# A GNN and mixture-of-experts kernel: capping and rounding the scatter places on GpSimd, not on VectorE

## The chip, the cores and the metric

One Trainium2 chip, one NeuronCore. The metric is the device time of one execution of the whole kernel, in microseconds (us), lower being better. All activations are float32.

## What is computed

A graph layer of two sparse products with batch normalisation, then a mixture-of-experts layer, both residual. The part that the change touches is the first sparse product, `agg[d] += w * h[s]` over the edges:

```python
def _spmm_plus_eye(rows, cols, vals, X):
    msgs = vals[:, None] * X[cols]
    agg = jax.ops.segment_sum(msgs, rows, num_segments=N)
    return agg + X
...
x = x + _L0_gnn_ref(_layernorm(x, axis=-1), src, dst, edge_weight, ...)
x = x + _L0_ffn_ref(_layernorm(x, axis=-1)[None], ...)[0]
```

There are N = 12,500 nodes of F = 256 features and E = 212,500 edges, given in the order of their second end.

## The kernel before

**Stages.** A first stage builds one message row of F + 4 = 260 floats for every edge and scatters it to `msgd` in HBM, at a place that sorts the messages by block of 125 source nodes. A second stage (line 1350 onwards) reads `msgd` block by block and sums the messages with matrix products; a third gathers rows back for the second sparse product; the expert layer runs beside that. A flag at the end of the first stage (`dve_verdict`, L1120 to L1180) lets every engine go on (`branch`, L2357): the second stage's first load of `msgd` starts only then.

**The first stage** works on G2 = 108 groups of 1,968 edges. Pairs of groups (NK = 54) share the counting of the edges' blocks. For each group g:

- VectorE (`dve_messages`, L835) turns counts into places and then into one-hot matrices: `dve_place` (L776: L784, L787, L791, L794, L797), `dve_sums` (L705) and `dve_slots` (L757) in one group of a pair, `dve_counts` (L722) and `dve_cells` (L737) in the other.
- TensorE gathers each edge's values with these one-hot matrices into `psum[1]` (`pe_place`, L874).
- VectorE's `dve_record` (L802) takes the result out of `psum[1]`: L812 and L814 fill the last four floats of the message rows in `msg[g % 3]`; L815 sums the pieces of the 16 rows' places into `idf[g]` (128 partitions x 5 floats), and, after a wait for L815's completion, L817 takes the minimum of the first four with `RMAX`, adds the constant `iota4` and writes them as int32 to `idxI[g % 4]`. L812, L814 and L817 raise `recd`, three per group.
- TensorE expands the node rows of the window (`pe_expand`, L899) into PSUM; ScalarE scales them into the message rows (`scale`, L970, L978; 16 per group).
- GpSimd (`pool_messages`, L1002) splits a node window for group g + 2 into a high and a low part (`split`, L1007 and L1009), waits for `recd` at 3(g + 1), and issues four scatters (L1029), each of 128 partitions x 4 rows, with `idxI` as the places. Scatter t of group g also waits for ScalarE's rows (`evc`) and for scatters of group g - 1 to have landed (`scat`): t = 0 for its t = 0 and 1, t = 1 for 2, t = 2 and 3 for 3.

**What sets the order.** Each engine runs one hand-written list, with semaphores between the engines. Three message buffers `msg` close a ring: `dve_record` of group g waits until all four scatters of group g - 3 have landed (L809). SyncE loads block numbers (`load_blocks`, L498, one load per pair), node windows (L1047) and fills the ends of the blocks (L1051); a node window waits for the split three groups earlier.

Of the kernel before, what the change touches and what calls it, by code (L numbers as in the profile page):

```python
# [9 lines left out]
ALU = mybir.AluOpType  # L10
ACT = mybir.ActivationFunctionType
AX = mybir.AxisListType
# [35 lines left out]
G2 = 108  # L48
# [6 lines left out]
RMAX = PADN + (NB - 1) * STRIDE + KC * P  # L55
# [5 lines left out]
VC = P + 4  # L61
# [152 lines left out]
def build(nc, x, src, dst, ew, W1, W2, gamma, beta, rw, w1, b1, w2, b2, out, force=None):  # L214
# [13 lines left out]
    with ExitStack() as ctx:  # L228
# [3 lines left out]
        def sem(name):  # L232
            return ctx.enter_context(nc.semaphore(name))
# [68 lines left out]
        cut = Cut(tabT)  # L302
# [20 lines left out]
        iota4 = cut(4)  # L323
# [8 lines left out]
        idf = [idfA[:, 5 * g:5 * g + 5] for g in range(G2)]  # L332
# [3 lines left out]
        loopD = winR[1][0:G2 // 2, :].rearrange("p (h n) -> p h n", h=2)  # L336
        loopI = winR[2][0:G2 // 2, 0:2].bitcast(I32)
        idxI = [cut(4).bitcast(I32) for i in range(4)]
        cut.at = 3 * P
        cum = cut(NG, NB)  # L340
        gb = cut(NG, NB)
# [41 lines left out]
        cut = Cut(X0)  # L383
# [27 lines left out]
        ld_sb = [sem(f"ld_sb{k}") for k in range(3)]  # L411
        ld_w = [sem(f"ld_w{k}") for k in range(3)]
        nrr, trir, bcd, rhsr, selr, slt, spr, prm = (sem(n) for n in ("nrr", "trir", "bcd", "rhsr", "selr", "slt", "spr", "prm"))
        recd, dlc, dlt, dtc, bcr, dtd, exq, evc, wsl = (sem(n) for n in ("recd", "dlc", "dlt", "dtc", "bcr", "dtd", "exq", "evc", "wsl"))
        msgz, fillm = sem("msgz"), sem("fillm")
        scat = [sem(f"scat{t}") for t in range(4)]
# [385 lines left out]
        def dve_record(e, own, g):  # L802

            q = psum[1][:, 0:VC]
            M = msg[g % 3].rearrange("p (t r k) -> p r t k", r=4, k=RW)
            if g < 3:
                e.wait_ge(msgz, g + 1)
            else:
                for t in range(4):  # L809
                    e.wait_ge(scat[t], 16 * (g - 2))  # L810
            e.wait_ge(dtc, g + 1)
            e.tensor_tensor(M[:, :, :, F:F + 2], q[:, 0:64].rearrange("p (v r t) -> p r t v", r=4, t=4)[:, :, :, 0:4:3],  # L812
                            r0z[:, 2 * g:2 * g + 2].rearrange("p (o u k) -> p o u k", o=1, u=1).broadcast_to([P, 4, 4, 2]), ALU.add).then_inc(recd, 1)
            e.tensor_reduce(M[:, :, :, F + 2:F + 3], q[:, 64:112].rearrange("p (v r t) -> p r t v", r=4, t=4), AX.X, ALU.add).then_inc(recd, 1)  # L814
            own.done(e.tensor_reduce(idf[g], q[:, 112:VC].rearrange("p (v t) -> p t v", t=5), AX.X, ALU.add))  # L815
            e.wait_ge(own.s, own.n)
            e.scalar_tensor_tensor(idxI[g % 4], idf[g][:, 0:4], float(RMAX), iota4, ALU.min, ALU.add).then_inc(recd, 1)  # L817

        def dve_rank(e, own, k):
            dve_sums(e, own, k)  # L820
# [181 lines left out]
        def pool_messages(e):  # L1002
            def split(g):
                e.wait_ge(ld_w[g % 3], 16 * (g // 3 + 1))
                if g >= 3:
                    e.wait_ge(exq, 8 * (g - 2))
                e.tensor_copy(winH[g % 3][:, :], winR[g % 3][:, :]).then_inc(wsl, 1)  # L1007
                e.wait_ge(wsl, 2 * g + 1)
                e.tensor_tensor(winL[g % 3][:, :], winR[g % 3][:, :], winH[g % 3][:, :].bitcast(F32), ALU.subtract).then_inc(wsl, 1)  # L1009
            h1_stored(e)  # L1010
            for k in range(3):
                e.memset(msg[k].rearrange("p (t k) -> p t k", k=RW)[:, :, F + 3], 0.0).then_inc(msgz, 1)
            split(0)
            split(1)
            for g in range(G2):
                if g + 2 < G2:
                    split(g + 2)
                e.wait_ge(recd, 3 * (g + 1))
                if g == 0:
                    e.wait_ge(fillm, 16 * NDUMP)  # L1020
                if g == GFILL:
                    e.wait_ge(fillm, 16 * (NDUMP + NB))
                for t in range(4):
                    e.wait_ge(evc, 16 * g + 4 * t + 4)
                    if g:
                        last = 3 if g == G2 - 1 else min(t + 1, 3)
                        for u in range(0 if t == 0 else last, last + 1):
                            e.wait_ge(scat[u], 16 * g)
                    e.indirect_dma_start(msgd, bass.IndirectOffsetOnAxis(ap=idxI[g % 4][:, t:t + 1], axis=0),  # L1029
                                         msg[g % 3][:, t * 4 * RW:(t + 1) * 4 * RW], None).then_inc(scat[t], 16)  # L1030
            e.wait_ge(vio, 2)
            for k in range(2):
                e.indirect_dma_start(loopd[k], bass.IndirectOffsetOnAxis(ap=loopI[:, k:k + 1], axis=0), loopD[:, k, :], None).then_inc(scat[k], 16)
# [86 lines left out]
        def dve_verdict(e, own):  # L1120

            def ready():
                e.wait_ge(own.s, own.n)

            def worst(col, of, limit, op=ALU.max, beyond=ALU.is_gt):
                own.done(e.tensor_reduce(vtmp, of, AX.X, op))
                ready()
                own.done(e.tensor_scalar(viol[0:NB, col:col + 1], vtmp, float(limit), None, beyond))
                ready()
            e.wait_ge(wsl, 2 * G2)  # L1130
            own.done(e.tensor_copy(loopC.rearrange("p (h j) -> p h j", h=2), idfA.rearrange("p (j h t) -> p h j t", h=2, t=5)[:, :, :, 4]))
            ready()
            e.tensor_copy(loopR.rearrange("p (h j) -> p h j", h=2), r0z.rearrange("p (j h k) -> p h j k", h=2, k=2)[:, :, :, 0]).then_inc(vio, 1)
            worst(2, ceT, 2048)
            own.done(e.tensor_tensor(tmpv, base[:, 1:G2 + 1], base[:, 0:G2], ALU.subtract))
            ready()
            worst(3, tmpv, 255)
            e.wait_ge(vsum, 1)
            q = psum[1][0:G2 // 2, :].rearrange("p (t h n) -> p t h n", t=2, h=2)
            own.done(e.tensor_copy(loopD, q[:, 0, :, :]))  # L1140
            ready()
            e.tensor_scalar(loopI, q[:, 1, :, 0], -64.0, None, ALU.add).then_inc(vio, 1)
            own.done(e.tensor_tensor(tmpv[:, 0:G2 - 2], ceT[:, 0:G2 - 2], cbT[:, 1:G2 - 1], ALU.subtract))
            ready()
            worst(4, tmpv[:, 0:G2 - 2], 4 * 129)
            worst(5, base[:, G2:G2 + 1], KC * P - 3)
            worst(6, base[:, G2:G2 + 1], FROW, ALU.min, ALU.is_lt)
            starts = r0z[0:1, :].rearrange("p (g k) -> p g k", k=2)[:, :, 0]
            own.done(e.tensor_tensor(tmpv[0:1, 0:G2 - 2], starts[:, 2:G2], starts[:, 0:G2 - 2], ALU.subtract))
            ready()  # L1150
            own.done(e.tensor_reduce(vtmp[0:1, :], tmpv[0:1, 0:G2 - 2], AX.X, ALU.min))
            ready()
            own.done(e.tensor_scalar(viol[0:1, 11:12], vtmp[0:1, :], float(P), None, ALU.is_lt))
            ready()
            for i, (g, n) in enumerate(EARLY):
                worst(8 + i, base[:, g:g + 1], PIECES[i + 1][1] * P, ALU.min, ALU.is_lt)
                first = r0z[0:1, 0:2 * g].rearrange("p (g k) -> p g k", k=2)[:, :, 0]
                own.done(e.tensor_reduce(vtmp[0:1, :], first, AX.X, ALU.max))
                ready()
                own.done(e.scalar_tensor_tensor(viol[0:1, 11:12], vtmp[0:1, :], float(n * R - 64), viol[0:1, 11:12], ALU.is_gt, ALU.add))  # L1160
                ready()
            own.done(e.tensor_reduce(vtmp, base[:, GFILL:GFILL + 1], AX.X, ALU.max))
            ready()
            e.tensor_scalar(viol[0:NB, 7:8], vtmp, float(FROW - 4), None, ALU.is_gt).then_inc(vio, 1)
            e.wait_ge(vsum, 2)
            own.done(e.tensor_reduce(flagf, psum[0][0:1, 0:12], AX.X, ALU.add))
            dve_tails(e, own)
            e.wait_ge(ld_pre, 64 + 32)
            e.tensor_tensor(loopT[0], loopT[0], loopT[1], ALU.add).then_inc(vio, 1)
            e.wait_ge(vsum, 4)  # L1170
            own.done(e.tensor_scalar(own1, psum[0][0:R, 128:128 + NB], 1.0, None, ALU.add))
            ready()
            own.done(e.tensor_tensor(flagf, flagf, tailW, ALU.add))
            if force is not None:
                ready()
                own.done(e.tensor_scalar(flagf, flagf, float(force), None, ALU.add))
            ready()
            scattered(e)
            e.wait_ge(evc, 16 * G2)
            e.tensor_scalar(flagI, flagf, 1.0, None, ALU.min).then_inc(flg, 1)  # L1180
# [1343 lines left out]
```

## Time and profile before

| | |
|---|---|
| Median of three runs | 4179.66 us (4177.39 to 4181.29) |
| The profiled execution: its time | 4164.97 us |
| The profiled execution: its span, first to last instruction | 4163.2 us |
| Busy over the whole span: TensorE, VectorE, ScalarE, GpSimd | 88%, 81%, 72%, 66% |
| The first stage's scatters, from the first to the last | 168.4 to 1185.9 us |

Durations below are from the profiled execution. An idle time stands with what ended it; a wait for several semaphores is put down to the one that came last by the profile, and on GpSimd the name is at times that of an engine that had long been done. The page calls spans on GpSimd rough.

### The profile page before, as it was taken

The page shows a single profiled execution, that of the slowest core. Times are in us where ns is not written, and L with a number is a line of the kernel's source. Part 1 is how long each engine was busy: PE and PEld are TensorE (multiplying, and loading weights), DVE is VectorE, ACT ScalarE, POOL GpSimd, SP SyncE. Part 2 cuts the span into 40 slices and gives each one's busy share as a digit, 9 for nine tenths or more (in the row PEclk, how much of TensorE's full clock was granted, in tenths as well). Part 3 has the DMA queues.
Part 4 walks back from the last instruction along what each step waited for, and adds up shares of the span by engine and source line. Part 5 has one row for each costly group of instructions (what it writes and reads, how often), then busy time and mean ns, then how long its engine had stood idle before and what let it go on. Part 6 is the DMA issues. An engine that isn't in the chain of part 4 may idle for free.

```text
span 4163.2 us, 84350 instructions
## 1 busy us (share of the span) xinstructions
PE 3659.8 (88%) x26914; PEld 3244.6 (78%) x26914; DVE 3389.0 (81%) x9530; ACT 2996.6 (72%) x6463; POOL 2743.1 (66%) x2961
## 2 busy tenths in 40 slices
PE   1588888888879999898669999999999999999999
PEld 1588888888867777777358888888888888888888
DVE  8799999998958888888558887787778788878776
ACT  2699998898967777777446766666676667666665
POOL 0377676676756665664677777777777777777651
PEclk9999999999989999999669999999999999999999
DMA  8788888888778898986744444444444444444331
GB/s 234 270 319 324 317 332 314 316 319 312 294 279 311 304 321 297 312 308 219 210 120 119 124 118 129 119 123 119 129 123 119 127 121 124 119 129 118 110 100 38
DMA packets 308794, 857.93 MB, mean 206 GB/s; under 512 B 47937, under 2 KB 133018, under 8 KB 305852
## 3 DMA queue, kind: packets, MB, share of 16 engines
q0 software_dynamic: 140032, 442.58, 31.9%
q1 hardware_dynamic: 166148, 396.53, 29.6%
q10 hardware_dynamic: 2172, 13.35, 0.9%
q8 instruction: 226, 3.70, 0.4%
q14 instruction: 216, 1.77, 0.1%
HBM read 545.71 MB, written 306.56 MB: 205 GB/s over the span
## 4 chain that ended last, share of the span: by engine, by line
PE 46%; DVE 22%; DMA 12%; ACT 7%; issue 7%; POOL 5%; SPq 0%; ACTq 0%; DVEq 0%; POOLq 0%
PE ps L1785 10%; PE ps L1764 9%; PE ps L1655 6%; DMA msgd<-A,tabT 5%; POOL G L1569 4%; PE ps L1483 4%; DMA G<-h,tabT 3%; DVE S L1429 3%; DVE low L1433 2%; ACT A L978 2%; PE ps L1214 2%; PE ps L1712 2%; DMA L<-msgd 2%; DVE A L791 2%; DVE OHP L784 2%
## 5 line engine op out<-in xcount | busy, mean ns | idle before, releaser
L1569 POOL DMA_INDIRECT G<-h,tabT x1440 | 1400.7, 973 | 517.2 <-issue 368.7
L1029 POOL DMA_INDIRECT msgd<-A,tabT x432 | 536.0, 1241 | 292.1 <-ACT A L978 156.5
L978 ACT ACTIVATE A<-ps,A 128x256 f32<-128x256 f32 x1728 | 690.8, 513 | 48.0 <-PE ps L913 45.8
L1636 ACT ACTIVATE gH<-G,tabT 128x256 fp32r<-128x256 f32 x720 | 363.1, 504 | 266.7 <-DMA G<-h,tabT 258.3
L1633 ACT ACTIVATE G<-G,tabT 128x256 f32<-128x256 f32 x720 | 362.9, 504 | 245.4 <-DMA G<-h,tabT 244.0
L912 PE MATMUL ps<-winH,DT 128*128 128x256 f32 x1728 | 473.0, 306 | 27.5 <-issue 17.8
L1616 DVE SCALAR_TENSOR_TENSOR gL<-G,tabT,gH 128x256 fp32r<-128x256 f32 x720 | 342.9, 478 | 161.2 <-ACT gH L1636 155.9
L1655 PE MATMUL ps<-G,s 128*125 128x256 f32 x1440 | 454.8, 399 | 19.9 <-ACT G L1633 15.5
L913 PE MATMUL ps<-winL,DT 128*128 128x256 f32 x1728 | 435.6, 284 | 0.0
L1605 DVE TENSOR_SCALAR s<-tabT 128x125 fp32r<-128x125 f32 x1600 | 434.2, 334 | 0.0
L2016 DVE SCALAR_TENSOR_TENSOR X<-ps,X 125x256 f32<-125x256 f32 x800 | 347.6, 477 | 20.6 <-PE ps L1785 19.8
L912 PEld LDWEIGHTS ps<-winH,DT 128*128 128x128 f32 x1728 | 332.9, 193 | 36.2 <-issue 26.1
L1863 ACT ACTIVATE ps<-ps,b1T 128x500 f32<-128x500 f32 (+1 forms) x432 | 263.2, 609 | 98.4 <-PE ps L1764 96.0
L913 PEld LDWEIGHTS ps<-winL,DT 128*128 128x128 f32 x1728 | 333.9, 193 | 0.0
L1408 POOL TENSOR_TENSOR low<-L,mH 128x256 fp32r<-128x256 f32 x267 | 223.7, 838 | 161.5 <-issue 131.6
L968 ACT ACTIVATE DT<-ps,tabT 128x512 fp32r<-128x512 f32 x432 | 319.7, 740 | 4.1 <-DMA h<-A 4.1
L1410 POOL COPY tabT<-L 128x12 f32<-128x12 f32 x400 | 228.2, 586 | 131.0 <-DVE S L1429 69.9
L1429 DVE TENSOR_SCALAR S<-gap,L 128x125 fp32r<-128x125 f32 x1068 | 289.1, 331 | 26.7 <-DMA L<-msgd 26.7
L1374 ACT ACTIVATE mH<-L 128x1024 fp32r<-128x1024 f32 x267 | 268.6, 1045 | 45.3 <-DMA L<-msgd 44.5
L1655 PEld LDWEIGHTS ps<-G,s 128*125 128x125 f32 x1440 | 247.0, 195 | 56.9 <-issue 28.2
L1657 PE MATMUL ps<-gH,s 128*125 128x256 f32 x800 | 261.3, 327 | 33.6 <-ACT gH L1636 17.2
L1433 DVE TENSOR_TENSOR low<-L,mH 128x768 fp32r<-128x768 f32 x267 | 265.4, 994 | 11.2 <-ACT mH L1374 11.1
(334 smaller groups left out, 10768.0 us busy)
## 6 DMA issues: line engine op xcount, KB each, us to landing
L<-msgd SPq DMA_DIRECT2D x400, 520.0 KB, 5.7
A<-sbd SPq DMA_DIRECT2D x54, 861.0 KB, 6.8
msgd<-A SPq DMA_DIRECT2D x100, 325.0 KB
G<-h,tabT POOLq DMA_INDIRECT x1440, 2.8
winR<-h SPq DMA_DIRECT2D x108, 128.0 KB
A<-in_x SPq DMA_DIRECT2D x10, 1120.0 KB
h<-A ACTq DMA_DIRECT2D x10, 1120.0 KB
acc<-h SPq DMA_DIRECT2D x10, 1120.0 KB
```

The costliest lines, as they stand in the source:

```text
L912: e.matmul(o, d_, winH[g % 3][:, :], start=True, stop=False)
L913: m = e.matmul(o, d_, winL[g % 3][:, :], start=False, stop=True)
L978: e.activation(M[:, n, 0:F], psum[4 + v % 4][:, (n % 2) * F:(n % 2 + 1) * F], ACT.Identity, scale=M[:, n, F + 2:F + 3]).then_inc(evc, 1)
L1029: e.indirect_dma_start(msgd, bass.IndirectOffsetOnAxis(ap=idxI[g % 4][:, t:t + 1], axis=0), msg[g % 3][:, t * 4 * RW:(t + 1) * 4 * RW], No ...
L1429: m = e.tensor_scalar(S3[:, k, :].rearrange("p (a b) -> p a b", b=5), B.iota, L3[:, k, F + 1:F + 2], None, ALU.is_equal)
L1569: e.indirect_dma_start(B.G[c % GRL], None, of, bass.IndirectOffsetOnAxis(ap=tab3[:, m, 0:1].bitcast(I32), axis=0)).then_inc(gatl[c % GRL], 16)
L1605: h = e.tensor_scalar(S[:, i * R:(i + 1) * R].rearrange("p (a b) -> p a b", b=5), gapL, tab3[:, m + i, 1:2], None, ALU.is_equal)
L1633: e.activation(B.G[c % GRL], B.G[c % GRL], ACT.Identity, scale=w_).then_inc(g_hi, 1)
L1636: e.activation(B.gH[term_of(c)][:, :], B.G[c % GRL], ACT.Identity, scale=w_).then_inc(g_hi, 1)
L1655: m = e.matmul(psum[q][0:R, 0:F], Sc.bitcast(F32), B.G[c % GRL], start=k == 0, stop=False)
L1764: m = e.matmul(psum[2 + q % 2][:, 0:n * R], wt[:, at:at + P], t[:, k * 512:k * 512 + n * R], start=s_ == 0, stop=s_ == 5)
L1785: m = e.matmul(psum[4 + q % 2][0:R, (j - h) * F:(j - h + 1) * F], t[:, k * 512 + j * R:k * 512 + (j + 1) * R], wt[:, at:at + F], start=s_ ...
```

## The change

GpSimd gets three small instructions per group, each of 128 partitions x 4 elements and each waiting for the one before it by a new semaphore `idp`: a minimum into one of two new buffers `idxF`, an add of `iota4`, and a copy that turns the floats into int32 in `idxI`. They stand between the wait for `recd` and the first scatter. VectorE's L817, and the wait for L815 ahead of it, go; L815 raises `recd` in L817's place. One wait for `recd` is added at the end of the stage, where `idfA` is read.

```diff
         idxI = [cut(4).bitcast(I32) for i in range(4)]
+        idxF = [cut(4) for i in range(2)]
...
-            own.done(e.tensor_reduce(idf[g], q[:, 112:VC].rearrange("p (v t) -> p t v", t=5), AX.X, ALU.add))
-            e.wait_ge(own.s, own.n)
-            e.scalar_tensor_tensor(idxI[g % 4], idf[g][:, 0:4], float(RMAX), iota4, ALU.min, ALU.add).then_inc(recd, 1)
+            e.tensor_reduce(idf[g], q[:, 112:VC].rearrange("p (v t) -> p t v", t=5), AX.X, ALU.add).then_inc(recd, 1)
...
                 if g == GFILL:
                     e.wait_ge(fillm, 16 * (NDUMP + NB))
+                e.tensor_single_scalar(idxF[g % 2], idf[g][:, 0:4], float(RMAX), op=ALU.min).then_inc(idp, 1)
+                e.wait_ge(idp, 3 * g + 1)
+                e.tensor_tensor(idxF[g % 2], idxF[g % 2], iota4, ALU.add).then_inc(idp, 1)
+                e.wait_ge(idp, 3 * g + 2)
+                e.tensor_copy(idxI[g % 4], idxF[g % 2]).then_inc(idp, 1)
+                e.wait_ge(idp, 3 * g + 3)
                 for t in range(4):
                     e.wait_ge(evc, 16 * g + 4 * t + 4)
...
             e.wait_ge(wsl, 2 * G2)
+            e.wait_ge(recd, 3 * G2)
```

## Rows read from the trace of the kernel before

**Rows 1.** Five stretches of the first stage: the sum and mean line of busy us.
```profile
sum 1000.00, PE 873.12 PEld 824.14 DVE 922.44 ACT 904.51 POOL 708.76; mean PE 174.62 PEld 164.83 DVE 184.49 ACT 180.90 POOL 141.75
```

**Rows 2.** Groups of VectorE, 160 to 1186 us: busy, mean ns | idle before, releasers.
```profile
L817 DVE SCALAR_TENSOR_TENSOR tabT<-tabT 128x4 int32<-128x4 f32 x108 | 25.2, 234 | 3.7
...
L812 DVE TENSOR_TENSOR A<-ps,A 128x32 f32<-128x32 f32 x107 | 20.1, 188 | 18.4 <-ACT A L961 11.3 <-DMA msgd<-A,tabT 5.5 <-issue 0.4
...
L763 DVE TENSOR_REDUCE tabT<-ps 123x32 int32<-123x64 f32 x53 | 11.9, 225 | 19.6 <-PE ps L870 18.6
```

**Rows 3.** Groups of GpSimd, 160 to 1186 us.
```profile
L1029 POOL DMA_INDIRECT msgd<-A,tabT x432 | 536.0, 1241 | 292.1 <-ACT A L978 156.5 <-DMA msgd<-A,tabT 97.6 <-issue 25.4
L1009 POOL TENSOR_TENSOR winL<-winR,winH 128x256 fp32r<-128x256 f32 x108 | 96.1, 890 | 9.3
L1007 POOL CAST winH<-winR 128x256 fp32r<-128x256 f32 x108 | 91.1, 844 | 2.9 <-DMA winR<-h 2.5
```

**Rows 4.** GpSimd in order of time, 479 to 496 us: start, duration, [idle before].
```profile
479.19 1.81 POOL L1029 DMA_INDIRECT msgd<-A,tabT  x1 [0.30 <-PE ps L913]
...
482.27 1.16 POOL L1007 CAST winH<-winR 128x256 fp32r<-128x256 f32 x1
483.51 0.72 POOL L1009 TENSOR_TENSOR winL<-winR,winH 128x256 fp32r<-128x256 f32 x1
487.48 1.32 POOL L1029 DMA_INDIRECT msgd<-A,tabT  x1 [3.24 <-DMA msgd<-A,tabT]
489.10 0.95 POOL L1029 DMA_INDIRECT msgd<-A,tabT  x1 [0.30 <-ACT A L978]
...
495.10 1.17 POOL L1029 DMA_INDIRECT msgd<-A,tabT  x1 [0.16 <-ACT A L978]
```

**Rows 5.** VectorE in order of time, 477 to 492 us: two records, and L744.
```profile
477.93 2.23 DVE L744 TENSOR_TENSOR A<-A 100x3936 bf16<-100x3936 bf16 x1
...
481.44 0.17 DVE L815 TENSOR_REDUCE tabT<-ps 128x5 f32<-128x20 f32 x1
481.64 0.41 DVE L817 SCALAR_TENSOR_TENSOR tabT<-tabT 128x4 int32<-128x4 f32 x1
481.96 1.21 DVE L784 TENSOR_TENSOR OHP<-tabT,A 123x2048 bf16<-123x2048 bf16 x1
...
490.68 0.19 DVE L814 TENSOR_REDUCE A<-ps 128x16 f32<-128x48 f32 x1
490.80 0.16 DVE L815 TENSOR_REDUCE tabT<-ps 128x5 f32<-128x20 f32 x1
491.00 0.17 DVE L817 SCALAR_TENSOR_TENSOR tabT<-tabT 128x4 int32<-128x4 f32 x1
491.08 1.23 DVE L784 TENSOR_TENSOR OHP<-tabT,A 123x2048 bf16<-123x2048 bf16 x1
```

**Rows 6.** One line's durations, ns, min/median/max: the second stage's small GpSimd copy.
```profile
L1410 POOL COPY tabT<-L x400: 182/852/938, 1203.3 to 1942.6; 128x12 f32<-128x12 f32 x134
```

**Rows 7.** The same copy as a group, 1186 to 1950 us.
```profile
L1410 POOL COPY tabT<-L 128x12 f32<-128x12 f32 x400 | 228.2, 586 | 131.0 <-DVE S L1429 69.9 <-ACT S L1371 60.6
```

**Rows 8.** GpSimd in order of time, second stage.
```profile
1503.09 0.85 POOL L1410 COPY tabT<-L 128x12 f32<-128x12 f32 x1 [0.44 <-DVE S L1429]
...
1534.05 0.73 POOL L1408 TENSOR_TENSOR low<-L,mH 128x256 fp32r<-128x256 f32 x1 [0.80 <-issue]
```

**Rows 9.** VectorE in order of time, second stage, beside rows 8.
```profile
1502.95 0.94 DVE L1433 TENSOR_TENSOR low<-L,mH 128x768 fp32r<-128x768 f32 x1
...
1534.39 1.20 DVE L1433 TENSOR_TENSOR low<-L,mH 128x768 fp32r<-128x768 f32 x1
```

**Rows 10.** The chain that ended last, 1140 to 1215 us: start, duration, what.
```profile
1195.70 0.27 DVE small L1171
...
1199.67 12.19 DMA L<-msgd
```

More of the change, by code:

```diff
@@ L413, in build @@
         nrr, trir, bcd, rhsr, selr, slt, spr, prm = (sem(n) for n in ("nrr", "trir", "bcd", "rhsr", "selr", "slt", "spr", "prm"))
+        idp = sem("idp")
         recd, dlc, dlt, dtc, bcr, dtd, exq, evc, wsl = (sem(n) for n in ("recd", "dlc", "dlt", "dtc", "bcr", "dtd", "exq", "evc", "wsl"))
```

## The prediction

> **What bounds the kernel now.** I read the busy time of five stretches of the first stage first. VectorE is busy for 922 of 1000 us, ScalarE for 905, TensorE for 873, GpSimd for 709 [rows 1]. The reader should see two engines near full and GpSimd seemingly free. The groups of VectorE come next: the idle time ahead of the record's first instruction, L812, is 18.4 us over the stage, 5.5 of them for scatters that had not landed; ahead of L763 it is 19.6, nearly all for TensorE [rows 2]. So VectorE hardly waits, and what it does in a group sets the stage's pace. The third view, the groups of GpSimd, corrects the first: its four scatters have 292.1 us of idle ahead of them [rows 3], but in order of time a scatter follows another by no less than 0.30 us, and follows the split by 0.16 [rows 4]. 324 x 0.30 + 108 x 0.16 = 114.5 us of the 292.1 are thus part of its work. What GpSimd really has free is 292.1 - 114.5 = 178 us, 1.6 per group, nearly all of it as waits such as the 3.24 us ahead of 487.48, for the scatters of the group before to land [rows 4]. The stage's end counts in full: the chain goes from VectorE's last small steps straight to the second stage's first load [rows 10].
>
> **VectorE: what is taken away.** In a short record, L784 starts 0.28 us after L815 (490.80 to 491.08); in a long one, where L817 is held up to 0.41 us, 0.52 (481.44 to 481.96) [rows 5]. L817's mean of 0.234 [rows 2] puts (0.234 - 0.17) / (0.41 - 0.17) = 27% of the records among the long ones, so the mean distance is 0.28 + 0.27 x 0.24 = 0.345 us. Without L817 and its wait, L784 can follow L815 as L815 follows L814, by 0.12 (490.68 to 490.80) [rows 5]. That is 0.225 x 108 = 24 us at most. At least it is 0.16 x 0.73 x 108 = 13 us, if in the long records whatever held L817 holds L784 instead. I take 20, nearer to the upper end, since only 27% of the records are in doubt.
>
> **GpSimd: what is added.** Three instructions in a row, 324 in all, each behind the completion of the one before. The step from one dependent GpSimd instruction to the next is the one from L1007's end at 483.43 to L1009's start at 483.51, 0.08 us [rows 4]; 324 x 0.08 = 26 us. The trace has no 128x4 GpSimd instruction in this stage. The nearest is the second stage's copy of 128x12: 0.18 us when free, 0.85 at the median [rows 6], 0.586 on average [rows 7]. Why it is long can be read off: the copy at 1503.09 takes 0.85 and ends at 1503.94, just behind VectorE's L1433, which ran from 1502.95 to 1503.89 [rows 8, 9]. A small GpSimd instruction that comes during such a VectorE instruction of two tensors waits for its end. The first stage is full of those (L784, L791, L744: 1.2 to 2.2 us each [rows 5]), and when the first of the three gets through, VectorE starts its next one ahead of the second. The bounds per instruction are therefore 0.18 and 0.85, and I take 0.586, a mean over copies that met VectorE busy and copies that did not, which is also what these three will meet. 324 x 0.586 = 190 us, with the steps 216.
>
> **The sum.** GpSimd has 178 us to cover 216. The cover works like this: the three instructions stand ahead of a group's first scatter, so where that scatter waits for landings they cost nothing, and where it doesn't (the odd-to-even step, 0.16 us at 495.10 [rows 4]) all four scatters and the next split go later, and the next landing wait shrinks. Used up over the stage, 38 us stick out. Behind the three are queued the four scatters and the split for group g + 2. The split is two groups early, and SyncE's window loads, which wait for it, three groups, so TensorE should not feel it first. What is late first is VectorE: its record of group g waits for the scatters of group g - 3. The 5.5 us at L812 [rows 2] show that this ring is already touched. GpSimd then sets the pace and the 20 us saved on VectorE become idle time. Something comes back: with VectorE's work down from 0.922 x 1026 = 946 to 926 us in a stage of about 1051, its share falls from 92% to 88%, and the time that GpSimd is held up falls alike. That time is (1.241 - 0.95) x 432 = 126 us of the scatters [rows 3, 4] and (0.586 - 0.18) x 324 = 131 of the new ones; 4.5% of 257 is 12. So 38 - 12 = 26, call it 25 us slower. The profiled execution took 4164.97 us (span 4163.2), 14.7 under the median of the runs; the sum adds to either: 4164.97 + 25 = 4190 for a like execution, 4179.66 + 25 = 4205 for the median.
>
> **Costed at nothing or little.** New holds on VectorE: L1433 at 1534.39 took 1.20 us instead of 0.94 when the GpSimd instruction of 1534.05 to 1534.78 was under way [rows 8, 9], 0.26 lost of an overlap of 0.39. An instruction shown as 0.18 can by that take at most 0.05, 324 x 0.05 = 16 us, at least nothing; I take 8. With GpSimd as the bound they lie inside VectorE's idle time; without it they come off VectorE's 20. L763's wait for TensorE starts from VectorE's own placing, behind the record, and moves with it. `recd` comes 0.2 us earlier for TensorE and ScalarE, which don't wait for it. The wait added at the stage's end is met before it is reached.
>
> **A rule against the trace.** A scatter that began at 479.19, inside L744 (477.93 to 480.16), took 1.81 us where the free one at 489.10 took 0.95 [rows 4, 5]. So a first scatter that the three push into L744 can lose 0.86 us, at most once in a pair, 54 x 0.86 = 46 us; I leave it in the range's upper part, as later scatters of the group already meet L744. The Trainium skill (SBUF — State Buffer, "Who interferes with whom") has it that a tensor_tensor with both inputs in SBUF stops GpSimd's reads and not its making of descriptors; by that rule this bound would be zero. The row speaks against it.
>
> **Rivals.** All hang on one price, p, of a new instruction: GpSimd's excess is 324 x (p + 0.08) - 178 - 12 us, zero at p = 0.51, and 0.1 us of p is 32 us.
> 1. *GpSimd hides it, VectorE's gain stays* (other side). With p below 0.45 the three fit into the landing waits, and the stage shortens by VectorE's 20 less the 8, up to 24: 12 to 24 us, 4163. For it: a free copy takes 0.18, and VectorE has stretches of small instructions that hold nothing up. Against it: 0.586 in the second stage, and the ring is close.
> 2. *The two cancel.* p of 0.46 to 0.53, or GpSimd hides it and the new holds on VectorE reach 16 us: within 8 us of 4180. L817's own 0.41 us beside 0.17 shows that VectorE does lose time to holds [rows 5]. The Trainium skill (Perfetto Trace Analysis, "Optimizing Scalar/DVE Operations") says of moving operations between these two that it "might not help", for the port that they share; by that rule this is the case to expect.
> 3. *Each waits as the median copy does.* p = 0.85: 302 - 178 = 124 us, less some 37 that come back as VectorE idles more, about 87: 4267. For it, each of the three can meet a fresh VectorE instruction; against it, the mean.
> 4. *The change doesn't do what it says*: L784 is held where L817 was, and VectorE gains only the 13 us. That makes the first case smaller, and doesn't touch the forecast.
>
> **How the numbers follow.** GpSimd as the bound by some 10 to 70 us: 0.44; the first rival 0.28; the second 0.21; the third 0.07. About 0.2%, 8 us, is what a measurement of this kernel can tell from no change. Faster 0.28, same 0.21, slower 0.51. The likeliest case gives 4205, its own range being 4188 to 4250. The range over the cases runs from VectorE's 24 us and a little more, 4153, to 4250, which takes in the pushed scatter's 46 on top of 25; outside are the third rival and the tails.
>
> **What would show it.** Right: the three new instructions of 0.4 to 0.7 us each on average; idle ahead of L812 for landings up from 5.5 to some 30 to 60 us; scatters' waits for landings well under 178 us; VectorE's busy share of the stage under 90%; the stage longer by some 25 us and all else alike. Wrong: new instructions under 0.4 us, L812's landing wait still near 5 and the last scatter earlier than 1186 us means the first rival; a stage longer by over 70 us means the third. If the stage is unchanged and the total isn't, the whole argument is at the wrong place.

## The result and the profile after

The changed kernel takes **4237.07 us** (median, 4234.09 to 4247.46) against 4179.66. The ratio on record is 1.0151 with a 95% interval of 1.0132 to 1.0171; the quotient of these two medians is 1.0137. That is 57 us slower by the medians and 63 by the ratio, where 25 were forecast. The profiled execution of after took 4234.09 us with a span of 4232.3, and lies 3 us under its median where that of before lay 14.7 under its own, so the two traces stand 69 us apart.

Nearly all of it is in the first stage, as the last scatter below shows. The busy time of the same five stretches, the sum line (beside [rows 1]):

```profile
sum 1000.00, PE 848.43 PEld 805.62 DVE 837.39 ACT 856.47 POOL 819.43; mean PE 169.69 PEld 161.12 DVE 167.48 ACT 171.29 POOL 163.89
```

GpSimd has gone up by 111, and the three others have all gone down: they wait. The last scatter starts at 1253.2 us instead of 1185.9, 67 us later. GpSimd's groups, 160 to 1240 us (beside [rows 3], though the window is longer here; L1023, L1025 and L1027 are the minimum, the add and the copy to int32, L1035 the scatter):

```profile
L1035 POOL DMA_INDIRECT msgd<-A,tabT x424 | 496.6, 1171 | 166.3 <-ACT A L978 86.2 <-issue 40.2 <-POOL tabT L1027 18.4
L1009 POOL TENSOR_TENSOR winL<-winR,winH 128x256 fp32r<-128x256 f32 x108 | 141.0, 1305 | 9.3
L1027 POOL CAST tabT<-tabT 128x4 int32<-128x4 f32 x107 | 82.2, 769 | 7.2
L1007 POOL CAST winH<-winR 128x256 fp32r<-128x256 f32 x108 | 78.0, 722 | 2.9 <-DMA winR<-h 2.6
L1023 POOL TENSOR_SCALAR tabT<-tabT 128x4 f32<-128x4 f32 x107 | 48.2, 451 | 0.0
L1025 POOL TENSOR_TENSOR tabT<-tabT 128x4 f32<-128x4 f32 x107 | 40.5, 379 | 8.9
```

The three instructions are 0.45 + 0.38 + 0.77 = 1.60 us a group. The split's L1009 went from 0.89 to 1.31 us. The page of the profile, which takes in all 432 scatters, has them at 504.5 us with 171.9 us of idle ahead: 120 of the 292.1 are gone. How much of what is left is still a wait is worked out further on.

The minimum, median and maximum of the three, in ns, tell why the means are high:

```profile
L1023 POOL TENSOR_SCALAR tabT<-tabT x108: 234/236/1187, 169.2 to 1245.3; 128x4 f32<-128x4 f32 x108
L1025 POOL TENSOR_TENSOR tabT<-tabT x108: 200/206/2090, 169.5 to 1245.7; 128x4 f32<-128x4 f32 x108
L1027 POOL CAST tabT<-tabT x108: 187/189/2076, 169.8 to 1245.9; 128x4 int32<-128x4 f32 x108
```

Most take 0.19 to 0.24 us; the rest are held. If none were, they would be 0.234 + 0.200 + 0.187 = 0.62 us a group, so 61% of their time is beyond that, and where it is long the rows show it behind VectorE. In order of time, GpSimd first, then VectorE (L713 compares the block numbers, L746 multiplies the counts, L814 opens the record), then SyncE's queue:

```profile
608.27 0.72 POOL L1009 TENSOR_TENSOR winL<-winR,winH 128x256 fp32r<-128x256 f32 x1
608.98 1.14 POOL L1023 TENSOR_SCALAR tabT<-tabT 128x4 f32<-128x4 f32 x1
610.21 1.18 POOL L1025 TENSOR_TENSOR tabT<-tabT 128x4 f32<-128x4 f32 x1
...
618.96 0.96 POOL L1009 TENSOR_TENSOR winL<-winR,winH 128x256 fp32r<-128x256 f32 x1
619.91 0.23 POOL L1023 TENSOR_SCALAR tabT<-tabT 128x4 f32<-128x4 f32 x1
620.23 0.20 POOL L1025 TENSOR_TENSOR tabT<-tabT 128x4 f32<-128x4 f32 x1
620.49 2.07 POOL L1027 CAST tabT<-tabT 128x4 int32<-128x4 f32 x1
622.85 1.10 POOL L1035 DMA_INDIRECT msgd<-A,tabT  x1 [0.29 <-POOL tabT L1027]
```

```profile
608.38 1.66 DVE L713 TENSOR_SCALAR A<-A,iota_p 100x3936 bf16<-100x3936 bf16 x1 [1.10 <-DMA A<-sbd]
610.14 1.18 DVE L718 TENSOR_TENSOR A<-A 100x1968 bf16<-100x1968 bf16 x1
...
614.72 0.19 DVE L814 TENSOR_TENSOR A<-ps,A 128x32 f32<-128x32 f32 x1 [0.76 <-DMA msgd<-A,tabT]
...
620.31 2.21 DVE L746 TENSOR_TENSOR A<-A 100x3936 bf16<-100x3936 bf16 x1
```

```profile
620.65 0.36 SPq L1053 DMA_DIRECT2D winR<-h  x1
621.06 0.42 SPq L501 DMA_DIRECT2D A<-sbd  x1
```

The copy that starts at 620.49 ends at 622.56, just behind L746's end at 622.52. The scatter follows it 0.29 us later, not 0.16: 14 us more over 108 groups. Behind a copy that is not held the distance is longer still:

```profile
631.81 0.19 POOL L1027 CAST tabT<-tabT 128x4 int32<-128x4 f32 x1
632.61 1.11 POOL L1035 DMA_INDIRECT msgd<-A,tabT  x1 [0.61 <-POOL tabT L1027]
```

It is 0.60 to 0.63 us behind 55 of the 108 copies, none of which took over 0.24 us, and 0.29 behind 34 copies of 0.62 to 2.08 us (worked out from the trace). That is another 55 x 0.32 = 18 us.

In SyncE's queue the window load starts only after the split has ended (619.92), and the load of the block numbers, which VectorE's L713 waits for, stands right behind it. VectorE's waits, 160 to 1240 us: total, times, longest:

```profile
DVE A L713 <- DMA A<-sbd: 55.3, 30, 4.6
DVE A L814 <- DMA msgd<-A,tabT: 46.4, 45, 2.2
DVE A L748 <- PE ps L856: 21.4, 25, 1.7
```

In the kernel before, the first two were 7.4 and 5.5 us.

### The profile page after: what moved, and what is told of

The parts are those of the page before. It is cut to its first block, busy times and chain, and to the rows that moved or that the text cites. A ratio compares the mean times of both kernels' runs of the same rounds, so it can differ in the third digit from the quotient of the medians.

```text
span 4232.3 us, 84569 instructions
## 1 busy us (share of the span) xinstructions
PE 3688.0 (87%) x26914; PEld 3274.6 (77%) x26914; DVE 3352.5 (79%) x9422; ACT 2997.2 (71%) x6463; POOL 2915.2 (69%) x3285
## 4 chain that ended last, share of the span: by engine, by line
PE 45%; DVE 17%; DMA 13%; ACT 10%; issue 7%; POOL 6%; SPq 0%; DVEq 0%; ACTq 0%; POOLq 0%
PE ps L1792 10%; PE ps L1771 9%; DMA msgd<-A,tabT 6%; PE ps L1662 6%; ACT A L978 4%; PE ps L1490 3%; POOL G L1576 3%; DMA G<-h,tabT 3%; DVE S L1436 3%; DVE low L1440 2%; PE ps L1221 2%; PE ps L1719 2%; DMA L<-msgd 2%; PE ps L881 2%; PE ps L1664 2%
## 5 line engine op out<-in xcount | busy, mean ns | idle before, releaser
L1035 POOL DMA_INDIRECT msgd<-A,tabT x432 | 504.5, 1168 | 171.9 <-ACT A L978 87.4
L912 PE MATMUL ps<-winH,DT 128*128 128x256 f32 x1728 | 489.7, 314 | 27.1 <-issue 17.6
L913 PE MATMUL ps<-winL,DT 128*128 128x256 f32 x1728 | 449.3, 291 | 0.0
L912 PEld LDWEIGHTS ps<-winH,DT 128*128 128x128 f32 x1728 | 347.0, 201 | 35.8 <-issue 25.4
L913 PEld LDWEIGHTS ps<-winL,DT 128*128 128x128 f32 x1728 | 346.7, 201 | 0.0
```

The source lines that it names most:

```text
L912: e.matmul(o, d_, winH[g % 3][:, :], start=True, stop=False)
L913: m = e.matmul(o, d_, winL[g % 3][:, :], start=False, stop=True)
```

## The experiments

Ratios are to the kernel before on the same chip. Microseconds in brackets behind a ratio are (ratio - 1) times 4172, about the median there.

**Which half of the change costs.** e_add is the kernel before with the three instructions added on buffers that nobody reads; VectorE keeps L817.

```diff
+                e.tensor_single_scalar(idxF[g % 2], idf[g][:, 0:4], float(RMAX), op=ALU.min).then_inc(idp, 1)
...
+                e.tensor_copy(idxJ[g % 4], idxF[g % 2]).then_inc(idp, 1)
+                e.wait_ge(idp, 3 * g + 3)
                 for t in range(4):
```

> The kernel before, with the three GpSimd instructions added on buffers that nobody reads; VectorE keeps L817 and its wait. Theory (GpSimd sets the pace, VectorE's gain turns into idle time): the same time as the changed kernel within 12 us, 4225 to 4249. Rival (VectorE's 20 us count as well): 20 us more than the changed kernel, about 4257. Rival (the loss comes from VectorE giving up L817 early, not from GpSimd): 4180.

Measured: 1.0142 [1.0125, 1.0159] (+59), the loss of the whole change within the intervals. What VectorE was spared is worth nothing beside this work of GpSimd.

e_half is the other half by itself: no work on GpSimd, and VectorE's L817 once per pair of groups, on both at once, behind the L784 that follows, so that nothing waits for L815.

```diff
+            if g >= 2 and g % 2 == 0:
+                dve_capped(e, g // 2 - 1)
...
-            e.wait_ge(own.s, own.n)
-            e.scalar_tensor_tensor(idxI[g % 4], idf[g][:, 0:4], float(RMAX), iota4, ALU.min, ALU.add).then_inc(recd, 1)
```

> The kernel before, with L817 for two groups in one VectorE instruction, put behind L784 so that it waits for nothing; GpSimd gets no instruction. VectorE saves (0.345 - 0.12) x 2 - 0.08 = 0.37 us a pair, 20 us in all. Theory (VectorE set the pace before): 4156 to 4170. Rival (the landings of the scatters already set it): 4174 to 4184.

Measured: 1.0023 [1.0013, 1.0033] (+10). No gain; but here the places of an even group also come a whole group late. e_first and e_pipe take that doubt away. e_first moves L815 ahead of L812 and L814, so that L817 finds it done:

```diff
             e.wait_ge(dtc, g + 1)
+            own.done(e.tensor_reduce(idf[g], q[:, 112:VC].rearrange("p (v t) -> p t v", t=5), AX.X, ALU.add))
```

> The kernel before, with L815 ahead of L812 and L814, so that L817 no longer waits for L815's completion: VectorE is spared about 0.1 us a group, some 11 us in all, and the places come no later. Theory VectorE sets the pace: 8 to 12 us faster, ratio 0.997 to 0.998. Theory loop (GpSimd's work and the landings hold VectorE back by as much as it gains): within 0.1% of before, with the waits for landings and block numbers up by about the gain.

e_pipe puts L817 of each group behind the next L784:

```diff
+            if g >= 1:
+                dve_capped(e, own, g - 1)
```

> The kernel before, with L817 of each group behind the L784 that follows, so that nothing of VectorE waits for L815: up to 20 us less VectorE work, and the places come 1.3 us later (not a group later, as with one instruction a pair). Theory VectorE sets the pace: 10 to 20 us faster, 0.995 to 0.9975, since a first scatter starts 13 us behind its record anyway. Theory loop: within 0.2% of before; slower only if the 1.3 us are felt by scatters.

Measured: e_first 1.0012 [1.0001, 1.0024] (+5), e_pipe 1.0019 [1.0008, 1.0029] (+8). VectorE did have less to do: in the 1000 us of the five stretches it was busy for 904.7 and 914.9 us, and for 881.3 in e_half, against 922.4. Three kernels spare VectorE time, and none is faster. **VectorE did not by itself set the pace of the kernel before**, though it was 92% busy and hardly waited.

**What the price of the instructions is made of.** e_set adds three dependent memsets of the same 128x4 size in the same place, which read no memory:

```diff
+                e.memset(idxF[g % 2], 0.0).then_inc(idp, 1)
+                e.wait_ge(idp, 3 * g + 1)
+                e.memset(idxF[g % 2], 1.0).then_inc(idp, 1)
...
+                e.memset(idxJ[g % 4].bitcast(F32), 0.0).then_inc(idp, 1)
```

> The kernel before, with three dependent GpSimd memsets of 128x4 in the place of the three instructions: as many instructions and waits, but none that reads SBUF. Theory (the three are dear because a reading instruction is held behind VectorE's two-tensor instructions): 3 x (0.13 + 0.08) x 108 = 68 us of GpSimd's time, inside its 178 us, so 4172 to 4190. Rival (the count of dependent instructions on the queue): as e_add, 4225 or more.

Measured: 1.0050 [1.0034, 1.0067] (+21). The groups of the three memsets, 160 to 1260 us:

```profile
L1028 POOL MEMSET tabT<- 128x4 f32 x108 | 33.2, 308 | 6.2
L1030 POOL MEMSET tabT<- 128x4 f32 x108 | 11.1, 103 | 6.2
L1026 POOL MEMSET tabT<- 128x4 f32 x108 | 10.7, 99 | 0.0
```

55 us of work in place of e_add's 49.6 + 36.4 + 98.7 = 185, and a third of the loss: most of the price is in what the three cost beyond 55 us, which the rows above show as holding by VectorE; but 55 us are not free either, although 178 us of "cover" were there.

e_copy leaves the minimum and the add with VectorE and gives GpSimd only the change to whole numbers:

```diff
-            e.scalar_tensor_tensor(idxI[g % 4], idf[g][:, 0:4], float(RMAX), iota4, ALU.min, ALU.add).then_inc(recd, 1)
+            e.scalar_tensor_tensor(idxF[g % 4], idf[g][:, 0:4], float(RMAX), iota4, ALU.min, ALU.add).then_inc(recd, 1)
...
+                e.tensor_copy(idxI[g % 4], idxF[g % 4]).then_inc(idp, 1)
+                e.wait_ge(idp, g + 1)
```

> The kernel before, with VectorE's L817 writing floats and one GpSimd copy turning them into int32: one of the three instructions, VectorE unchanged. Theory of the prediction (GpSimd's 178 us of waits are used up first): 108 x (0.6 + 0.08) = 73 us are covered, 4168 to 4182. Theory now (each us added to GpSimd shows by a third from the first one, as the memsets' 66 us gave 21 and the three instructions' 190 gave 56 to 60): 20 to 25 us more than before, 4190 to 4202.

Measured: 1.0027 [1.0012, 1.0042] (+11), for 69.9 us of copies (0.648 each): just above what full cover allowed, and about half of the 20 to 25 that the other theory wanted.

**By which way the lateness reaches VectorE.** Two were seen in the profile of after: the ring of three message buffers (L814) and the block numbers queued behind a window load (L713). e_sp is the changed kernel with the two loads exchanged:

```diff
-                if g + 3 < G2:
-                    window(g + 3)
...
+                if g + 3 < G2:
+                    window(g + 3)
```

> The changed kernel, with SyncE's load of block numbers moved ahead of the node window in its queue, so that it no longer stands behind a wait for GpSimd's split. Theory (GpSimd's own work sets the pace, the late load is only one way in which VectorE is told): VectorE's wait for the load at L713 falls from 55 us to under 10, its wait for landings at L814 rises by about as much, time within 15 us of the changed kernel, 4222 to 4250. Rival (the queue of SyncE is what costs): 40 to 55 us come back, 4182 to 4197.

Measured: 1.0275 [1.0258, 1.0292] (+115), worse than the change alone, which neither case had. The wait at L713 is gone and that for landings has tripled:

```profile
DVE A L814 <- DMA msgd<-A,tabT: 141.7, 49, 4.9
```

The earlier load of block numbers now meets other scatters. From the end of a group's second scatter to its landing (worked out for the first 104 groups from the trace's scatters and semaphore events) it took a mean of 7.3 us in even and 3.4 in odd groups of the kernel before, and 3.7 and 7.3 in e_sp.

Three kernels have a fourth message buffer, with four instead of eight of ScalarE's buffers DT to make room: the kernel before, e_half, and the changed kernel.

```diff
-        msg = [A(MW) for i in range(3)]
+        msg = [A(MW) for i in range(4)]
...
-                    e.wait_ge(scat[t], 16 * (g - 2))
+                    e.wait_ge(scat[t], 16 * (g - 3))
```

> The kernel before with four message buffers and four DT buffers. Theory now: the ring held the kernel before back only now and then, 4155 to 4178. Rival (the ring has no part): 4170 to 4185.

> One VectorE instruction a pair for the places (as in the run with L817 for two groups at once), with four message buffers and four DT buffers. Theory now: with the deeper ring VectorE sets the pace and its 20 us count, 12 to 24 us under the kernel before with four buffers. Rival (the chain of scatters and their landings sets the pace whatever the ring): within 6 us of the kernel before with four buffers.

> The changed kernel with four message buffers instead of three, so that a record waits for the landings of four groups back; the room comes from four DT buffers instead of eight. Theory now (GpSimd's lateness reaches VectorE through the ring of three, and there is time elsewhere): most of the loss goes, 4170 to 4205. Rival (GpSimd's queue itself is full): 4225 or more, with under 60 us of idle ahead of the scatters beyond the usual steps.

Measured: e_ring4_before 1.0010 [1.0000, 1.0020], so that the exchange of buffers costs next to nothing; e_ring4_half 1.0053 [1.0036, 1.0070], some 18 us worse than e_ring4_before, which neither case had; e_ring4_after 1.0215 [1.0194, 1.0236] (+90), worse than with three buffers. No wait for landings is left at the record of e_ring4_after, but L713 (L714 there) has more than taken it over:

```profile
DVE A L714 <- DMA A<-sbd: 121.6, 43, 4.8
```

e_ring4_sp joins the two edits on the changed kernel, which shuts both ways.

> The changed kernel with four message buffers (and four TensorE operand buffers, to make room) and with SyncE's load of the block numbers ahead of the window load that waits for the split: neither of the two ways is left by which GpSimd's lateness was seen to reach VectorE. Theory A: GpSimd's own loop with its landings is the pace, and the ways only hand it on: 4225 us or more, with the wait in a third place (TensorE's window or ScalarE's buffers). Theory D: the two ways are the loss, GpSimd could keep up if VectorE were free to run ahead: back to 4195 or less.

Measured: 1.0193 [1.0176, 1.0210] (+81). The block numbers come in time (9.5 us of waits), the record waits for landings for 0.4 us, and the wait stands in a third place, for the matrix products whose windows come late:

```profile
DVE tabT L766 <- PE ps L871: 121.6, 51, 8.3
```

So these ways hand the lateness on; shutting them cures nothing, and the cause is on GpSimd's side. Why all three are slower than the change alone stays open.

**Where on GpSimd it costs, and how much.** In e_odd and e_even, the three instructions run once per pair, on both groups' places (128x8), ahead of the odd or of the even group's first scatter:

```diff
+                if g % 2 == 1 or g == 0:
+                    places(g, 1 if (g == 0 and 1) or g == G2 - 1 else 2)
```

> The changed kernel, with GpSimd's three instructions done once a pair, on 128x8, ahead of the first scatter of the odd group, for that group and the next. That is where GpSimd waits for landings anyway (2.7 us a pair in the kernel before). Theory now (a pair is a loop: two even scatters, their landing of some 7 us, then the odd group's 8 us of GpSimd work; what stands ahead of the odd group's first scatter is hidden, what stands ahead of the even group's is not): all of the 100 us added are hidden, 4165 to 4190. Rival (what counts is how much GpSimd does, wherever it stands, by a third): 4200 to 4212.

> The same three instructions once a pair on 128x8, but ahead of the first scatter of the even group, for that group and the next. Theory now: as much work as in the odd placing, and none of it hidden except by shorter landings: 4205 to 4245, at least 20 us over the odd placing. Rival (the amount of work alone): within 8 us of the odd placing.

Measured: e_odd 1.0041 [1.0024, 1.0058] (+17), with 41.5 + 41.0 + 39.1 = 122 us of the three; e_even 1.0068 [1.0046, 1.0091] (+28), with 16.0 + 12.4 + 94.5 = 123. The odd place is the cheaper, by some 11 us (the two intervals overlap; of the 8 and 4 runs, on one chip, only one of e_odd is slower than any of e_even) and not by the 20 or more that the expectation wanted, nor is its work hidden as that wanted. Half as many instructions cost a quarter to under a half of the change's loss.

The opposite direction: e_cut takes work off GpSimd in the kernel before. From the fourth group on, the split's L1009 is left out, so the expansion uses old low parts of the node rows.

```diff
-                e.tensor_tensor(winL[g % 3][:, :], winR[g % 3][:, :], winH[g % 3][:, :].bitcast(F32), ALU.subtract).then_inc(wsl, 1)
...
+                else:
+                    e.tensor_copy(winH[g % 3][:, :], winR[g % 3][:, :]).then_inc(wsl, 2)
```

> The kernel before, but from the fourth group on GpSimd doesn't subtract the high part of a node window from it (one instruction of 0.89 us a group less, 94 us in all; its wait and step go too). It leaves out the low part of the node rows in the message rows, the expansion uses old low parts. Theory A: the stage's pace is a loop of GpSimd's work and of the landings of the even group's scatters, shared with VectorE, so taking work off GpSimd shortens the stage: 4110 to 4155 us, and VectorE's waits for the block numbers and for landings fall further. Theory B: the landings alone pace the stage, and GpSimd's own work is beside it: within 10 us of before. Theory C: VectorE alone sets the pace: only what GpSimd's subtraction held VectorE up by comes back, at most some 15 us. Mixed up with A: GpSimd's subtraction no longer meets VectorE's instructions either way.

e_cut_half and e_cut_pipe have the same cut, with VectorE's savings of e_half and e_pipe.

> The same cut with VectorE's last small instruction once per pair and behind L784, which spares VectorE about 20 us (the low part of the node rows is left out as in the run beside it). Theory A: with GpSimd shorter by 94 us VectorE is the nearer limit, and its 20 us now count: 10 to 20 us under the run beside it. Theory B or a loop that still holds: no gain, within 5 us of the run beside it, as without the cut.

> The same on the kernel without GpSimd's subtraction for the later groups (it leaves out the low part of the node rows). Beside the run with that cut alone, ratio 0.9934 to before. If VectorE's saving failed to count there because the places of a group came a whole group late, it counts now: 0.989 to 0.991. If the landings of the scatters hold the pace by themselves: 0.993 to 0.995.

Measured: e_cut 0.9934 [0.9918, 0.9951] (-28), for 93 us of L1009 taken away. e_cut_half 0.9947 [0.9930, 0.9963] and e_cut_pipe 0.9950 [0.9937, 0.9963]: VectorE's saving is worth nothing here either. So the half of theory A that says "with GpSimd lighter, VectorE's time counts" fell. So did its forecast for VectorE's waits: those for block numbers and landings are 9.3 and 13.4 us, where they were 7.4 and 5.5. Windows that come sooner are not the gain: TensorE waited for the split for 7.4 us in e_cut and 7.7 before. The scatters of e_cut, 160 to 1186 us:

```profile
L1032 POOL DMA_INDIRECT msgd<-A,tabT x432 | 525.8, 1217 | 389.2 <-ACT A L978 282.1 <-DMA msgd<-A,tabT 61.2 <-issue 33.0
```

Idle time ahead of the scatters has grown to 389.2 from 292.1 us, by about as much as was taken away. It is not a bank of free time: it grows and shrinks with GpSimd's work while the stage moves too.

## Why the prediction was right and wrong

**Right: the sign, and GpSimd as the bound.** The case called likeliest was the one that came: GpSimd sets the pace, and VectorE's gain becomes idle time. By the busy time and the distance of the scatters, VectorE's work fell from 0.922 x 9.51 = 8.77 to 0.837 x 10.12 = 8.47 us a group, 32 us in all, with 20 forecast, and none of it shows. Its share is 84%, under the 90% named, and the ring's wait rose to 46.4 us, inside the 30 to 60 named. The last scatter is late, and the rest of the kernel is unchanged within 2 us. In after GpSimd waits, beyond its steps, for 25 of the 1083 us from the first scatter to the last (worked out below).

**Right in size: the price of the instructions.** Forecast 324 x (0.586 + 0.08) = 216 us. Measured 48.5 + 40.7 + 82.4 = 171.6 over all 108 groups, and some 16 of steps (8.9 and 7.2): 188, 13% less. The distance of two dependent instructions is 8.9 / 107 = 0.083 us, as taken. The other relief came in pieces that cancel: the scatters got shorter, 536.0 to 504.5, and L1007, 91.1 to 78.0, but L1009 got longer, 96.1 to 141.0; together 0, with 12 forecast. Why L1009 is held longer was not tried. The 46 us that pushed scatters might have lost did not come: of the scatters over 1.5 us, 45 had started under L744 in the kernel before, and 4 under the same line (L746) in after.

**Wrong: a step put at nothing, and the cover.** The sum let the first scatter follow the last new instruction for no more than it had followed the split. It follows by 0.29 and 0.61 us instead of 0.16: 14 + 18 = 32 us that had no term. And "used up over the stage, 38 us stick out" took the whole 178 us of waits as free for new work before anything is lost. Of the 171.9 us of idle in after, 324 x 0.30 + 108 x 0.29 + 18 = 147 are steps, and 25 are waits that are left: 153 of the 178 were used. So the sum of after is 188 + 32 of new work less 153 of cover: 67, as by the last scatter. Against the forecast's 26, before it was rounded to 25, the step adds 32, the cover that was not used 25 and the missing relief 12, and the lower price takes 28 off. That the price erred to the other side is luck, and it hid part of the miss.

That the cover is not free until it is used up is seen better where less was added. The table has what each run added to GpSimd (busy time of the added instructions, without steps) and what it cost; by the forecast's reading, all but the last two would have cost nothing:

```
run      added to GpSimd, us   cost, us
e_cut          -93               -28
e_set          +55               +21
e_copy         +70               +11
e_odd         +122               +17
e_even        +123               +28
after         +171               +63
e_add         +185               +59
```

There is a cost on either side of the kernel before, a seventh to nearly four tenths of what is added, and no point where it begins.

**Why the waits were not all cover.** More rows of the kernel before, ahead of those of [rows 4]; GpSimd in order of time:

```profile
468.65 1.51 POOL L1029 DMA_INDIRECT msgd<-A,tabT  x1 [3.06 <-DMA msgd<-A,tabT]
...
476.44 1.18 POOL L1029 DMA_INDIRECT msgd<-A,tabT  x1 [0.16 <-ACT A L978]
477.92 0.96 POOL L1029 DMA_INDIRECT msgd<-A,tabT  x1 [0.30 <-ACT A L978]
```

An odd group's scatters begin at 468.65, those of the even group follow them and the split by 0.16 us at 476.44, and the next odd group's begin at 487.48, when the even group's second scatter, issued until 478.88, has landed: 7.79 + 2.44 + 8.60 = 18.83 us for the pair, a loop in which no result of VectorE is waited for. The 3.24 us of wait ahead of 487.48 are the end of a landing that starts with the even group's scatters. By this loop, work ahead of those pushes the landing back with them, and the wait doesn't shrink by it; only work behind the second scatter fits into the wait. The prediction wrote that the three "go later, and the next landing wait shrinks". The trace of before had this row; to ask where the wait begins was missing.

How near the loop is to binding can be counted. Of some 424 scatters of a kernel, those that start less than 1.0 us after the last landing they need (worked out from the trace) are 132 in the kernel before, 217 in e_cut and 26 in after. With less work on GpSimd, landings decide more often, which fits with VectorE's saving being worthless in e_cut too; with more, GpSimd's own work does, scatter on scatter.

The loop alone does not give the sizes: it would make the odd place nearly free and the even place cost its 123 us, where they cost 17 and 28. Beyond the step, the waits ahead of the odd groups' first scatters fell in both, from 138 us to 49 in e_odd and 60 in e_even (worked out from the traces). So the loop is argued from the rows, and the two runs bear out which place is the dearer, not by how much. One reason is at hand: the landing of the even groups got shorter as they came later, 7.3 us to 5.6 in e_even and 5.9 in after, 54 x 1.7 = 92 us back in e_even. That it is the block numbers' load, which runs beside it, that sets part of this time is argued from e_sp alone, where the long landing changed groups with the load. Why e_odd's work was not hidden in full stays open.

**Wrong, with no weight in the sum: the premise that VectorE sets the pace.** e_first, e_pipe and e_half show that it didn't by itself, and with that the first rival (12 to 24 us faster) had no ground, at any price of the instructions: the 0.28 given to faster were too many. "TensorE should not feel it first" was true, but past it one thing was missed on a queue that the change moves: the block numbers stand behind the window load on SyncE, and their wait, 55.3 us, became larger than the ring's. e_sp, e_ring4_after and e_ring4_sp show that this wait is one more place for the same lateness, and not its cause.

**Not settled.** What each engine and the landings hold of the pace of the kernel before. Of the chain that ended last, 356 of the 1000 us from 180 us on are VectorE's, 267 TensorE's, 216 landings, 91 ScalarE's and 9 GpSimd's (worked out from the trace): it passes through all of them. A kernel in which a group's scatters don't wait for landings of the group before would tell; it wasn't tried, since that wait orders writes to the same rows.

TensorE's clock is open too. Two stretches of the kernel before and of after; the last three columns are the mean granted clock, as a share of full speed, the DMA share and GB/s:

```profile
360.00:560.00 200.00, 175.15 (x2070) 165.10 (x2070) 189.61 (x468) 183.74 (x472) 140.08 (x129) 0.99 0.88 324
```

```profile
360.00:560.00 200.00, 169.34 (x1931) 161.01 (x1930) 167.15 (x418) 170.46 (x434) 164.54 (x177) 0.93 0.85 301
```

From the first scatter to the last, the granted clock was at the lower of its two levels (1.2 instead of 2.4 GHz) for 34 us in the kernel before and for 143 in after, and TensorE's busy time went from 8.29 to 8.54 us a group, 27 us in all (worked out from the traces). TensorE had waited longer as well: 119.6 us ahead of its L881, for VectorE, instead of 73.7. No run holds the clock, so what it has of the 67 us isn't shown. It can't be the whole: e_sp is 52 us slower than after at about the same mean clock (0.94 and 0.93), and in after GpSimd has only 25 us of waits in which a late TensorE could show.

No run that computes the whole reference was faster than the kernel before.

## What to carry to other kernels

The sum of the waits over a stage is the most that new work can find as cover, and not what is free before anything is lost: here 55 us of work cost 21 with 178 us of waits there. Before idle time is counted, follow the wait back to the instruction that started the transfer, and ask whether the new work stands ahead of it: if so, the wait can move along instead of shrinking. Count the steps on either side of the new work too. And an engine at 92% with hardly a wait need not be the pace; it costs a run in which that engine alone has less to do to know, and such a run should be weighed before time is moved to a neighbour that closes a loop.

## What was not expected of the hardware

A GpSimd instruction of 128x4 has two prices: 0.19 to 0.24 us free, and up to 2.09 us when it starts under one of VectorE's long ones, where it ends within 0.1 us of the end of that (620.49 to 622.56 under L746, 622.52). The mean of the three, 0.45, 0.38 and 0.77, depends on where in VectorE's order each falls, so that the same three on 128x8 took 0.75, 0.75 and 0.71 in e_odd and 0.30, 0.23 and 1.75 in e_even.

The memsets of e_set were held in one case alone. Of the 108 second memsets, 24 took over 0.3 us, and all 24 had started under VectorE's L714 (worked out from the trace; L713 in after); those that started under the two-input L719, L721, L794 and L747, 28 of them, took 0.1 us like the free ones. In after, the reading L1025 took over 0.3 us under those same lines (L718, L720, L722 and L746 there), 39 times. A held memset on GpSimd, and VectorE beside it:

```profile
606.06 1.02 POOL L1028 MEMSET tabT<- 128x4 f32 x1
```

```profile
605.29 1.75 DVE L714 TENSOR_SCALAR A<-A,iota_p 100x3936 bf16<-100x3936 bf16 x1
```

It ends at 607.08, as L714 does at 607.04. The first memsets took 0.1 us throughout, also the 24 that started under these L714, 0.15 to 0.16 us ahead of the second. L714 itself took 1.75 us there and 1.23 at the least, and the split's L1012 ended 0.67 us into it (605.21 + 0.75); that it was still held itself when the first memset ran is argued, not tried. The Trainium skill (SBUF — State Buffer, "Who interferes with whom") has it that a VectorE instruction with two inputs in SBUF stops GpSimd instructions that read SBUF and not those that only write it, while a tensor_scalar can enter a mode that takes both ports. The trace agrees with both halves, the first memsets apart: 1.02 us for a memset under the tensor_scalar L714, 2.07 us for a reading copy under the two-input L746.
